# Reordered feed-forward pieces, four residual buffers and kept rows normalised by ScalarE in an attention and mixture-of-experts layer

### What is the reference?

```python
x = layernorm(x + attention(x))          # x: 32 x 256 x 128, 16 heads of 8, rotary, causal
# feed-forward layer, tokens as 8192 rows
scores, experts = top_k(softmax(xf @ Wr), 2)          # 8 experts, each with 320 places
y_fb = gelu(xf @ fw1 + fb1) @ fw2 + fb2               # dense: 128 -> 512 -> 128
for e in range(8):
    # first 320 eligible rows of expert e are kept; a row over that falls back to y_fb for good
    y = where(overflow, y_fb, y)
    y[idx] += (gelu(xf[idx] @ W1[e] + b1[e]) @ W2[e] + b2[e]) * w_e[idx]
x = layernorm(x + y)
```

### Which lines change?

The pieces of the dense feed-forward stand elsewhere in TensorE's order. The residual sums go into four buffers (two of them in space that the attention has left) and have their own semaphore; sums stand ahead of the statistics in VectorE's order, and scale and bias have two buffers. The kept rows are normalised by ScalarE, with a bias computed by GpSimd; the last two additions of fb2 go from VectorE to GpSimd. The order of loads, stores, normalisations and deviations follows.

```diff
-        resid2 = [sb(f"resid2{i}", [P, WIDE // P, D]) for i in range(2)]
+        resid2 = [sb(f"resid2{i}", [P, WIDE // P, D])[:, :, :] for i in range(2)] + [
+            kept_space[:, (1 + TOP_K) * KEPT_GROUPS * D + i * WIDE:(1 + TOP_K) * KEPT_GROUPS * D + (i + 1) * WIDE]
+            .rearrange("p (s d) -> p s d", s=WIDE // P) for i in range(2)]
-        minus_mean2 = sb("minus_mean2", [P, WIDE // P])
-        rstd2 = sb("rstd2", [P, WIDE // P])
+        minus_mean2 = [sb(f"minus_mean2{i}", [P, WIDE // P]) for i in range(2)]
+        rstd2 = [sb(f"rstd2{i}", [P, WIDE // P]) for i in range(2)]
...
 # SyncE, load_x1 (and TensorE, ff_out)
-                    sp.wait_ge(ln2, m * 10 - 19)
+                    sp.wait_ge(sum2, m - 1)
...
 # TensorE
             ff_out(0, 0, 1, 2, 3)
+            pe.wait_ge(x1T_kept, BATCH)
+            hidden(2, 0, 1)
             count(0)
-            pe.wait_ge(x1T_kept, BATCH)
-            hidden(2, 0, 1, 2)
+            hidden(2, 2, 3)
             count(1)
...
             count(8)
             hidden(5, 0, 1, 2, 3)
             ff_out(4, 0, 1, 2, 3)
-            hidden(6, 0, 1)
+            hidden(6, 0, 1, 2, 3)
+            ff_out(5, 0, 1)
             compact_chunk(0)
-            hidden(6, 2, 3)
+            ff_out(5, 2, 3)
+            hidden(7, 0)
             compact_chunk(1)
-            ff_out(5, 0, 1, 2, 3)
+            hidden(7, 1, 2, 3)
+            ff_out(6, 0)
             compact_chunk(2)
...
-            hidden(8, 0, 1, 2, 3)
+            ff_out(7, 3)
+            hidden(9, 0, 1, 2)
             compact_chunk(6)
-            ff_out(7, 0, 1)
+            hidden(9, 3)
+            ff_out(8, 0, 1)
             compact_chunk(7)
-            ff_out(7, 2, 3)
-            hidden(9, 0, 1, 2, 3)
-            ff_out(8, 0, 1)
-            fill_slots(0)
             ff_out(8, 2, 3)
-            fill_slots(1)
             hidden(10, 0, 1, 2, 3)
             ff_out(9, 0, 1)
+            fill_slots(0)
+            ff_out(9, 2, 3)
+            fill_slots(1)
+            hidden(11, 0, 1, 2, 3)
+            ff_out(10, 0, 1, 2, 3)
             transpose_inputs(0)
-            ff_out(9, 2, 3)
 
             expert_hidden(0)
             transpose_inputs(1)
-            hidden(11, 0, 1)
+            hidden(12, 0, 1)
...
-            hidden(11, 2, 3)
             expert_hidden(2)
...
-            ff_out(10, 0, 1)
+            ff_out(11, 0, 1)
...
-            ff_out(10, 2, 3)
+            ff_out(11, 2, 3)
...
-            hidden(12, 0, 1)
+            hidden(12, 2, 3)
...
-            hidden(12, 2, 3)
+            hidden(13, 0)
             expert_out(7)
 
-            ff_out(11, 0, 1, 2, 3)
-            hidden(13, 0, 1, 2, 3)
+            hidden(13, 1, 2, 3)
             ff_out(12, 0, 1, 2, 3)
...
 # ScalarE
+            def normalise_kept(n):
+                act.wait_ge(rstd3_sb, 3 * n + 3)
+                for g in range(*COMBINED[n]):
+                    act.activation(y_kept[0][:, g, :], y_kept[0][:, g, :], ACT.Identity, bias=minus_mean3[:, g:g + 1],
+                                   scale=rstd3[:, g:g + 1]).then_inc(kept_out, 1)
...
             gelu(15, 0, 1, 2, 3)
+            normalise_kept(0)
+            normalise_kept(1)
             normalise(13)
+            normalise_kept(2)
+            normalise_kept(3)
             normalise(14)
             normalise(15)
...
 # VectorE
-                if m >= 2:
-                    dve.wait_ge(out_sb, m * 4 - 4)
-                dve.tensor_tensor(resid2[m % 2][:, :, :], ff_out_bank[m % 2][:, :], x1_in[m % 2][:, :, :],
-                                  ALU.add).then_inc(ln2, 1)
+                if m >= 4:
+                    dve.wait_ge(out_sb, m * 4 - 12)
+                dve.tensor_tensor(resid2[m % 4][:, :, :], ff_out_bank[m % 2][:, :], x1_in[m % 2][:, :, :],
+                                  ALU.add).then_inc(sum2, 1)
...
             rank_tokens(7)
             residual_stats(2)
+            residual_sum(3)
...
-            residual_sum(3)
+            residual_sum(4)
             hot_chunk(0)
             hot_chunk(1)
             residual_stats(3)
             residual_aggregates(3)
-            residual_sum(4)
+            residual_sum(5)
...
-            add_fb2(12)
-            ff_residual(11)
-            add_fb2(13)
             ff_residual(12)
             combine_rows(0)
             combine_rows(1)
-            normalise_rows(0)
-            normalise_rows(1)
-            add_fb2(14)
             ff_residual(13)
             combine_rows(2)
             combine_rows(3)
-            normalise_rows(2)
-            normalise_rows(3)
-            add_fb2(15)
             ff_residual(14)
             ff_residual(15)
...
 # GpSimd
-                if m >= 1:
-                    pool.wait_ge(out_sb, m * 4)
+                if m >= 2:
+                    pool.wait_ge(out_sb, m * 4 - 4)
...
             deviations(12)
+            add_fb2(14)
             kept_deviations(0)
             kept_deviations(1)
             deviations(13)
+            add_fb2(15)
             kept_deviations(2)
             kept_deviations(3)
             deviations(14)
```

More of the change, by code:

```diff
@@ L263, in layer_kernel @@
         rstd3 = sb("rstd3", [P, KEPT_GROUPS])
+        minus_mean3 = sb("minus_mean3", [P, KEPT_GROUPS])
+        minus_one3 = sb("minus_one3", [P, KEPT_GROUPS])
         minus_half3 = sb("minus_half3", [P, KEPT_GROUPS])
@@ L342, in layer_kernel @@
         fb2_late = sem("fb2_late")
+        sum2 = sem("sum2")
         ln2 = sem("ln2")
@@ L392, in layer_kernel @@
         TOP2_STEPS = 13
-        FB2_BY_POOL = 10
+        FB2_BY_POOL, FB2_BY_VECTOR = 10, 14
         ff_hidden_bank, expert_hidden_bank, ff_out_bank = bank[0:2], bank[2:4], bank[4:6]
@@ L615, in _ @@
                 load_w2(e)
-            for m in range(6):
-                load_x1(m + 2)
-                store_out(m)
+            load_x1(2)
+            store_out(0)
+            load_x1(3)
+            load_x1(4)
+            store_out(1)
+            load_x1(5)
+            load_x1(6)
+            store_out(2)
+            load_x1(7)
+            store_out(3)
             load_x1(8)
+            store_out(4)
             load_x1(9)
+            store_out(5)
+            load_x1(10)
+            load_x1(11)
             store_out(6)
-            load_x1(10)
+            load_x1(12)
             load_w1(2)
             load_w1(3)
+            store_out(7)
             load_w2(2)
-            store_out(7)
-            load_x1(11)
+            load_w1(4)
             store_out(8)
-            load_w1(4)
             load_w2(3)
@@ L634, in _ @@
             load_w1(6)
+            load_x1(13)
             load_w2(5)
-            load_x1(12)
             load_w1(7)
@@ L640, in _ @@
             load_w2(7)
-            load_x1(13)
+            store_out(11)
+            load_x1(14)
             for i in range(2):
@@ L647, in _ @@
                     sp.dma_start(y_kept[k][:, first:end, :], y_places[k][:, first:end, :]).then_inc(y_kept_dma[n], 16)
-            store_out(11)
-            load_x1(14)
             store_out(12)
@@ L877, in ff_out @@
                     if m >= 2:
-                        pe.wait_ge(ln2, m * 10 - 19)
+                        pe.wait_ge(sum2, m - 1)
                     if m == 1:
@@ L955, in _ @@
             ff_out(0, 0, 1, 2, 3)
+            pe.wait_ge(x1T_kept, BATCH)
+            hidden(2, 0, 1)
             count(0)
-            pe.wait_ge(x1T_kept, BATCH)
-            hidden(2, 0, 1, 2)
+            hidden(2, 2, 3)
             count(1)
-            hidden(2, 3)
-            ff_out(1, 0, 1)
+            ff_out(1, 0, 1, 2)
             count(2)
-            ff_out(1, 2, 3)
-            hidden(3, 0)
+            ff_out(1, 3)
+            hidden(3, 0, 1)
             count(3)
-            hidden(3, 1, 2, 3)
+            hidden(3, 2, 3)
+            ff_out(2, 0)
             count(4)
-            ff_out(2, 0, 1, 2)
+            ff_out(2, 1, 2, 3)
             count(5)
-            ff_out(2, 3)
-            hidden(4, 0, 1)
+            hidden(4, 0, 1, 2)
             count(6)
-            hidden(4, 2, 3)
-            ff_out(3, 0)
+            hidden(4, 3)
+            ff_out(3, 0, 1)
             count(7)
-            ff_out(3, 1, 2, 3)
+            ff_out(3, 2, 3)
             count(8)
@@ L979, in _ @@
             ff_out(4, 0, 1, 2, 3)
-            hidden(6, 0, 1)
+            hidden(6, 0, 1, 2, 3)
+            ff_out(5, 0, 1)
             compact_chunk(0)
-            hidden(6, 2, 3)
+            ff_out(5, 2, 3)
+            hidden(7, 0)
             compact_chunk(1)
-            ff_out(5, 0, 1, 2, 3)
+            hidden(7, 1, 2, 3)
+            ff_out(6, 0)
             compact_chunk(2)
-            hidden(7, 0, 1)
+            ff_out(6, 1, 2, 3)
             compact_chunk(3)
-            hidden(7, 2, 3)
-            ff_out(6, 0, 1)
+            hidden(8, 0, 1, 2, 3)
             compact_chunk(4)
-            ff_out(6, 2, 3)
+            ff_out(7, 0, 1, 2)
```

(138 more changed lines are left out.)

### Where does the old version spend its time?

The page is one execution under the profiler, slowest core; times in us unless marked ns, Lnnn a source line. Parts: engine busy times, 40 slices in busy tenths (PEclk is TensorE's granted clock), DMA queues, the critical chain, the costliest instruction groups (busy, mean ns, idle before and its releaser), DMA issues. The chain is left out here.

```text
span 717.8 us, 20945 instructions
## 1 busy us (share of the span) xinstructions
PE 611.3 (85%) x6874; PEld 400.6 (56%) x6874; DVE 500.9 (70%) x1349; ACT 399.4 (56%) x837; POOL 387.0 (54%) x680
## 2 busy tenths in 40 slices
PE   1168888999999999999999999987898899899910
PEld 0024455666666666666666666554566566677710
DVE  7266676888888888888888888737799973123740
ACT  0114566677777776776776677675444534533520
POOL 8003454565665565565665665654124666776234
PEclk9997999999999999999999999999999999999975
DMA  2343334333333333333233333100321223542411
GB/s 64 73 119 94 102 94 109 78 81 84 90 77 89 80 80 89 77 84 90 72 85 88 74 86 81 34 18 10 110 59 30 60 67 109 154 131 72 132 44 35
DMA packets 95639, 57.53 MB, mean 80 GB/s; under 512 B 20438, under 2 KB 86311, under 8 KB 95568
## 3 DMA queue, kind: packets, MB, share of 16 engines
q1 hardware_dynamic: 93672, 53.14, 28.6%
q0 software_dynamic: 1920, 3.79, 1.7%
HBM read 32.04 MB, written 25.07 MB: 80 GB/s over the span
## 5 line engine op out<-in xcount | busy, mean ns | idle before, releaser
L1841 POOL TENSOR_SCALAR_AFFINE_SELECT probs<-probs 128x256 f32<-128x256 f32 (+1 forms) x384 | 190.0, 500 | 182.9 <-ACT probs L1055 172.1
L1055 ACT ACTIVATE probs<-bank 128x512 f32<-128x512 f32 x384 | 215.5, 597 | 60.2 <-PE bank L746 60.0
L1315 DVE TENSOR_REDUCE row_max<-bank 128x2 f32<-128x512 f32 (+8 forms) x384 | 192.8, 550 | 42.5 <-PE bank L723 40.6
L746 PE MATMUL bank<-q_ring,KM 128*128 128x256 bf16 (+1 forms) x1024 | 143.6, 249 | 14.1 <-DMA q_ring<-shift_out 9.3
L746 PEld LDWEIGHTS bank<-q_ring,KM 128*128 128x128 bf16 x1024 | 70.3, 98 | 75.1 <-issue 35.2
L710 PE MATMUL bank<-KM,q_ring 128*32 128x512 bf16 (+6 forms) x1536 | 95.6, 336 | 12.5 <-DMA KM<-stacked_parts 7.2
L761 PE MATMUL bank<-probs,V 128*32 128x256 f32 x1024 | 81.2, 390 | 2.1 <-POOL probs L1841 2.1
L1068 ACT ACTIVATE KM<-bank,fb 128x512 f32<-128x512 f32 x64 | 43.4, 685 | 55.0 <-PE bank L815 53.5
L815 PE MATMUL bank<-x1T_all,fw 128*128 128x512 f32 x128 | 65.5, 635 | 0.4 <-ACT KM L1068 0.4
L884 PEld LDWEIGHTS bank<-fw,KM 128*128 128x128 f32 x512 | 60.6, 194 | 4.5 <-issue 4.1
L884 PE MATMUL bank<-fw,KM 128*128 128x128 f32 x512 | 62.2, 279 | 0.0
(11 more groups left out here) (184 smaller groups left out, 1008.0 us busy)
## 6 DMA issues: line engine op xcount, KB each, us to landing
stacked_parts<-parts SPq DMA_DIRECT2D x128, 64.0 KB, 2.1
KM<-stacked_parts SPq DMA_DIRECT2D x128, 48.0 KB
q_ring<-stacked_parts SPq DMA_DIRECT2D x96, 48.0 KB
x_in<-in_L_attn_x SPq DMA_DIRECT2D x32, 128.0 KB, 2.2
stacked_parts<-parts SPq DMA_DIRECT2D x32, 128.0 KB, 2.0
x_rows<-x SPq DMA_DIRECT2D x32, 128.0 KB, 1.9
x_in<-x_rows SPq DMA_DIRECT2D x16, 256.0 KB, 3.1
w<-in_L_ffn_W SPq DMA_DIRECT2D x16, 256.0 KB, 3.1
```

What stands on the lines that cost most here:

```text
L746: mm = pe.matmul(score_ps[i % 2][:, h * width:(h + 1) * width], KM[b.mod][:, first + h, j, kb * P:(kb + 1) * P], QS[b.mod][:, j, kb * P:T] ...
L1055: act.activation(probs[:, i, :], score_ps[i % 2][:, :], ACT.Exp, scale=SCALE).then_inc(p_sb, 1)
L1315: reduced = dve.tensor_reduce(row_max[:, s, g0:g0 + count], max_ring[u % 2][:, at:at + count * keys].rearrange("p (g k) -> p g k", k=keys) ...
L1841: pool.affine_select(out=diag, in_=diag, pattern=[[0, heads], [1, P]], compare_op=ALU.is_ge, fill=0.0, base=0, channel_multiplier=-1).then ...
```

### What were the times without the change?

| | |
|---|---|
| time, median of 3 runs | 716.06 us (714.98 to 717.11) |
| the profiled execution | 719.49 us, span 717.8 us |
| mean granted TensorE clock, share of full | 0.964 |
| TensorE busy | 611.3 us (85%) |
| VectorE busy | 500.9 us (70%) |
| ScalarE busy | 399.4 us (56%) |
| GpSimd busy | 387.0 us (54%) |

### Faster or slower?

The kernel now needs 1.5% less time.

The changed kernel took 705.02 us (median of 4 runs, 703.72 to 706.84) against 716.25 us of the kernel before (4 runs): a ratio of 0.9846, 95% interval 0.9820 to 0.9873, so 11.2 us faster. The profiled execution of it took 706.84 us, its span was 705.1 us.

The account below looks back on a forecast made before the run. The prediction took TensorE to set the end after VectorE's one-hot chunks, with a chain behind it. TensorE ending 7 us earlier and 4 us saved in that chain made 11 us: about 705.5 us, range 700 to 711.5 us.

Parts of the forecast that it names:

- ten pieces: Feed-forward pieces on TensorE, eight before the last one-hot chunk, two before the first gathered-row transpose: 9.1 us filling 8.9 idle.
- TensorE's lead: At the end of TensorE's products: TensorE should end about 7 us earlier.
- the charge of 2 us for new waits: Expert stretch on TensorE: thinner filling and a first product waiting for the copied transpose cost 2 us.
- That TensorE sets the end: After the one-hot chunks to 685.3 us: TensorE, nearly dense, sets that stretch's end, with a chain behind it.
- The 6 us tail: From TensorE's end to the last normalisation: sum, statistics, scale and normalisation need about 6 us instead of 10.2, saving 4.
- The rival over GpSimd: Expert stretch: GpSimd's gathers, scatters and thinner filling delay each of eight experts 1.8 us, some 719 us; chance slower 0.05.
- the forecast's 7 and 4 us: TensorE ending about 7 us earlier, plus 4 us saved in the chain behind it; together 11 us.

### Why the prediction came out near, and which steps missed

The main cause of the 11.2 us: products that were moved ahead into TensorE's idle time (with the order of sums and the buffers that came with them, which were not timed apart) and work taken off VectorE together moved one chain earlier, the load of the rows that the experts keep, and VectorE's combinations, sums and statistics behind it. In the two profiled executions, whose spans differ by 12.7 us, and counted from the first feed-forward output, the last normalisation ended 12.65 us earlier: 7.27 us because the first combination came earlier, 4.41 us because VectorE's chain from it to the last variance took 17.33 instead of 21.74 us, and 0.97 us behind that, where GpSimd no longer waits for ScalarE to leave the one buffer of scale and bias. With the row normalisations and two additions moved off VectorE alone the kernel took 713.75 us (3.7 us less by the ratio, interval 1.6 to 5.7), with the order and the buffers alone 709.78 us (ratio 0.9863, interval 0.9819 to 0.9908), with both 705.02 us.

In the kernel before, VectorE waited for TensorE's product of step 12, came to the first combination without a wait, and GpSimd waited at the end for ScalarE:

```profile
667.23 0.69 DVE L1494 TENSOR_TENSOR resid<-bank,x_in 128x512 f32<-128x512 f32 x1 [2.75 <-PE bank L884]
...
669.55 0.61 DVE L1768 SCALAR_TENSOR_TENSOR probs<-probs,kept 128x128 f32<-128x128 f32 x2
...
692.33 1.01 POOL L1872 TENSOR_TENSOR rstd<-var_eps,minus_half 128x4 f32<-128x4 f32 x1 [1.82 <-ACT y_out L1151]
```

**The idle time is filled.** The prediction put ten pieces, 9.1 us, into 8.9 us of idle time. TensorE's idle time between 545 and 575 us went from 6.33 to 1.08 us and its wait for the gathered expert inputs from 2.55 to 0.80 us. The step held in the main: 7.0 us of the 8.9 were filled. The rest of the ten pieces found room where the prediction had not counted: from 505 to 520 us TensorE's busy time rose from 11.57 to 13.29 us and its granted clock from 0.89 to 1.00, and the first transpose of gathered rows came at the same time, 88.5 and 88.7 us behind the first output. VectorE was the pace there before and after (29.2 and 29.1 us busy of 30), and the gathers began at the same time, 83.1 us behind the first output in both kernels.

**TensorE's lead was mis-sized.** The prediction charged 2 us for new waits in the expert stretch and let TensorE end 7 us earlier. It ended 11.9 us earlier. From the first transpose of gathered rows to the last expert product it took 55.5 instead of 63.1 us; five pieces fewer are 4.6 us of that. So the charge of 2 us for new waits is the term that failed: the other 3 us are waits and time at the lower clock that went rather than came. TensorE's idle time in that stretch fell from 3.52 to 1.69 us: three waits for ScalarE's expert activations, 1.65, 0.43 and 0.91 us before, are gone, against one new wait of 0.65 us for a copied transpose. That leaves some 1.2 us for products that ran slower before: the granted clock from 590 to 605 us was 0.89 before, behind the idle 2.55 us, and 1.00 after (one of the waits before, then the two stretches, before and after):

```profile
612.15 1.34 PE L936 MATMUL bank<-xgT,w 128*128 128x320 f32 x4 [1.65 <-ACT KM L1159]
```

```profile
590.00:605.00 15.00, 12.33 (x57) 8.57 (x56) 3.43 (x13) 6.84 (x15) 10.88 (x13) 0.89 0.32 90
```

```profile
590.00:605.00 15.00, 13.35 (x77) 9.52 (x75) 3.56 (x13) 8.41 (x18) 11.61 (x16) 1.00 0.42 109
```

With two blocks put back behind the first transpose TensorE idled 2.60 us ahead of it, the mean granted clock from 592 to 597 us fell to 0.61, near the 0.5 of the 1.2 GHz level, and the kernel took 707.61 us. The Trainium skill, "TensorE: Matmul & The Clock Gate", Part 1, says that the throttled state is the default and that activity releases it; these traces agree, with 1.00, 0.89 and 0.61.

**That TensorE sets the end was wrong for the changed kernel.** The prediction let the end follow TensorE's, with a tail from there to the last normalisation that falls from 10.2 to 6 us. It measured 9.4 us. VectorE takes up the last sum 3.9 us after TensorE's end, because it is still busy with the chain that began when the kept rows landed. With three blocks of the last output computed twice TensorE ended 2.5 us later and the kernel took 704.68 us, no longer than without. The 6 us tail exists where TensorE is late: with the moved work alone it was 6.8 us, and the end came 4.1 us earlier, as the step had it. So the lead was 4.9 us larger than forecast, the tail 3.4 us longer, and the two misses largely cancelled in the total: that it came within 0.5 us of the measured time is luck in these two terms. (The sum itself, 716.1 less 11 us, gives 705.1 us, not 705.5.)

**The rival over GpSimd named the right engine and the wrong effect.** The prediction named as the way to a slower kernel that GpSimd's transfers and thinner filling make each expert wait 1.8 us more. Behind the first transpose TensorE has no such wait above 0.65 us. But GpSimd is indeed without a gap from its first gather of expert inputs to its last write, 69 us with a transfer every 1.3 us. Before the change it had itself waited 2.82 us for ScalarE and 1.89 us for the last expert, and these waits went: its last write came 4.6 us earlier. That is why only 7.3 of TensorE's 11.9 us reached the first combination: TensorE had set it before, the landing of GpSimd's writes set it afterwards. With three more gathers of kept rows on GpSimd the last write came 3.7 us later and the last normalisation 2.4 us; with six left out they came 2.75 and 0.8 us earlier. There the load of the kept rows went out right behind the load of x1 that waits for the sum of step 12 and took 1.0 us longer, and a combination beside GpSimd's addition lost another 1 us. Two chains end nearly even there. How much slack each has to the half microsecond stays open: the kernel varies by more than 1 us from run to run, and why the load of the kept rows went out 1.2 us sooner behind the last write with the extra gathers was not tried.

### What carries over to other kernels?

An earlier end of the busiest engine is worth only what the next chain lets through: look up, for the first instruction of the tail, which of its waits would come second, before its whole lead is added to a sum. A short idle time of TensorE costs more than itself where the products behind it run at the lower clock, so ask first which gap a filler piece closes: here two blocks taken out of such a gap cost 2.6 us by the medians. And two halves of a change are best timed each alone: here the halves moved the last normalisation by 8.2 and 4.1 us and the whole by 12.65, close to the forecast's 7 and 4 us, although TensorE's end, which the forecast had put between them, is not what sets the end.

### What did the runs show of the hardware?

A combination of two groups on VectorE (two tensor inputs in SBUF) takes 0.61 us alone and took 1.66 us where it ran beside GpSimd's addition of 1.27 us; in the kernel with the moved work alone a combination of three took 1.89 us beside one of 1.36 us, and 0.88 us elsewhere. Statistics beside such an addition, with one input, stayed at 0.68 us. The Trainium skill, "GPSIMD Engine Reference", section 1, says that GpSimd's SBUF interface is shared with VectorE and that instructions with two SBUF inputs contend for it; these rows agree.

The load of the kept rows took 2.7 to 2.9 us from its issue to the first combination in the four kernels where it went out alone and VectorE waited for it, and 3.9 and 4.2 us in the two where the load of x1 for a step (256 KB) went out 0.5 us ahead of it. That this load is the cause was not tried apart.
